# GpSimd's products of a layer in two instructions, each waited for by itself

## The diff under test

Each of GpSimd's two product instructions becomes two: tiles 0 and 1 in the first, and in the second tiles 2 and 3 (layer 1) or tile 2 (layer 2). Each raises the layer's semaphore by one. TensorE waits ahead of tile 0 for the first and ahead of tile 2 for the second. The two other waits on that semaphore, of SyncE and of ScalarE, count two for a step. Buffers, tiles and order are otherwise as they were.

```diff
+POOL_PARTS = {1: ((0, 2), (2, 2)), 2: ((0, 2), (2, 1))}
...
-                    sp.wait_ge(pool_full[2], s)
+                    sp.wait_ge(pool_full[2], 2 * s)
...
-                nc.gpsimd.tensor_tensor(
-                    pool_prod[layer][:, :, :, :],
-                    s_sb[layer][:, :, :].unsqueeze(2).broadcast_to([P, 2, n, CH]),
-                    rep_tiles(s, t, n), ALU.mult).then_inc(pool_full[layer], 1)
+                for at, width in POOL_PARTS[layer]:
+                    nc.gpsimd.tensor_tensor(
+                        pool_prod[layer][:, :, at:at + width, :],
+                        s_sb[layer][:, :, :].unsqueeze(2).broadcast_to([P, 2, width, CH]),
+                        rep_tiles(s, t + at, width), ALU.mult).then_inc(pool_full[layer], 1)
...
-                        pe.wait_ge(pool_full[layer], s + 1)
                         for j in range(n):
+                            if j % 2 == 0:
+                                pe.wait_ge(pool_full[layer], 2 * s + j // 2 + 1)
...
-                    act.wait_ge(pool_full[layer], s)
+                    act.wait_ge(pool_full[layer], 2 * s)
```

## The program it belongs to

```python
e = jnp.stack([tbl_0[ids[:, 0]], ..., tbl_31[ids[:, 31]]], axis=1)      # (2048, 32, 16)
x0 = xk = e
for W in (W0, W1, W2):                                                  # (32, hk, 64)
    xk = relu(einsum('bmd,bhd,mhk->bkd', x0, xk, W))
    outs.append(sum(xk, axis=2))
z = concatenate(outs, axis=1)
h = concatenate([z, dense_ctx], axis=1)
h = maximum(h @ W_top1 + b_top1, 0)
h = maximum(h @ W_top2 + b_top2, 0)
y = h @ W_top3
```

## The kernel as it stood

| what | before |
|---|---|
| median of 3 runs | 1289.43 us (1288.3 to 1289.97) |
| the profiled execution, its own time | 1288.96 us |
| its span in the profile | 1287.2 us |
| TensorE busy | 1135.4 us (88%) |
| VectorE busy | 1106.8 us (86%) |
| ScalarE busy | 859.1 us (67%) |
| GpSimd busy | 987.1 us (77%) |
| of that, 32 products of layer 1 | 286.5 us |
| of that, 32 products of layer 2 | 216.5 us |
| of that, 512 gathers | 485.2 us |

### One profiled run, no edit

The page is one execution under the profiler, slowest core; times in us unless marked ns, Lnnn a source line. Parts: engine busy times, 40 slices in busy tenths (PEclk is TensorE's granted clock), DMA queues, the critical chain, the costliest instruction groups (busy, mean ns, idle before and its releaser), DMA issues.

```text
span 1287.2 us, 13650 instructions
## 1 busy us (share of the span) xinstructions
PE 1135.4 (88%) x5136; PEld 388.8 (30%) x5136; DVE 1106.8 (86%) x409; ACT 859.1 (67%) x861; POOL 987.1 (77%) x582
## 2 busy tenths in 40 slices
PE   0158999999999999999999999999999999999898
PEld 0012333333333333333333333333333333333243
DVE  0057999999999999999999999999999999999800
ACT  0145887777777778777777777778777777776342
POOL 7788888888888888888888888888888887444200
PEclk9989999999999999999999999999999999999999
DMA  2353443333334444433433344443333334333000
GB/s 49 104 203 103 154 153 131 114 136 143 140 112 155 154 153 154 153 120 108 146 144 123 135 152 154 155 155 128 114 136 143 136 115 153 150 150 104 27 7 0
DMA packets 44185, 162.96 MB, mean 127 GB/s; under 512 B 14580, under 2 KB 26612, under 8 KB 31816
## 3 DMA queue, kind: packets, MB, share of 16 engines
q1 hardware_dynamic: 27736, 157.87, 32.0%
q0 software_dynamic: 16384, 4.23, 3.0%
HBM read 142.64 MB, written 19.41 MB: 126 GB/s over the span
## 4 chain that ended last, share of the span: by engine, by line
POOL 31%; PE 26%; ACT 24%; issue 12%; DMA 3%; DVE 2%; SPq 1%; ACTq 0%; DVEq 0%; POOLq 0%
PE acc L391 21%; POOL pool_prod L291 19%; POOL emb L270 12%; ACT x_sb L510 9%; ACT s_sb L522 6%; ACT emb L486 4%; ACT x0t L495 2%; DMA rows_dram<-x0t 2%; ACT x_ps L531 2%; DVE slot L330 2%; PE s_ps L467 1%; DMA rep_a<-rows_dram 1%; SPq L175 1%; PE x_ps L467 1%; PE tr L467 1%
## 5 line engine op out<-in xcount | busy, mean ns | idle before, releaser
L391 PE MATMUL acc<-slot,w_sb 128*64 128x512 f32 x3840 | 856.5, 598 | 42.4 <-DVE slot L330 42.2
L270 POOL DMA_INDIRECT emb<-in_tbl,ids_sb x512 | 485.2, 948 | 152.8 <-issue 151.0
L391 PEld LDWEIGHTS acc<-slot,w_sb 128*64 128x64 f32 x3840 | 272.9, 138 | 593.3 <-issue 530.2
L330 DVE TENSOR_TENSOR slot<-x_ps,rep_a 128x3072 f32<-128x3072 f32 (+1 forms) x128 | 355.2, 2816 | 6.4 <-ACT x_ps L531 3.9
L291 POOL TENSOR_TENSOR pool_prod<-s_sb,rep_a 128x4096 f32<-128x4096 f32 x32 | 286.5, 8952 | 49.7 <-ACT s_sb L522 49.3
L522 ACT ACTIVATE s_sb<-x_sb 32x1024 f32<-32x1024 f32 x256 | 270.0, 1055 | 4.1
L510 ACT ACTIVATE x_sb<-acc 64x512 f32<-64x512 f32 x256 | 151.6, 592 | 169.0 <-PE acc L391 166.1
L330 DVE TENSOR_TENSOR slot<-s_ps,rep_a 128x3072 f32<-128x3072 f32 (+2 forms) x98 | 222.2, 2295 | 35.8 <-PE acc L391 16.4
L391 PE MATMUL acc<-pool_prod,w_sb 128*64 128x512 f32 x896 | 206.0, 599 | 53.1 <-POOL pool_prod L291 53.1
L330 DVE TENSOR_TENSOR slot<-tr,rep_a 128x3072 f32<-128x3072 f32 (+1 forms) x62 | 172.7, 2816 | 67.9 <-DMA rep_a<-rows_dram 56.9
L291 POOL TENSOR_TENSOR pool_prod<-s_sb,rep_b 128x3072 f32<-128x3072 f32 x32 | 216.5, 6765 | 14.4 <-ACT s_sb L522 14.4
(11 more groups left out here) (40 smaller groups left out, 163.3 us busy)
## 6 DMA issues: line engine op xcount, KB each, us to landing
rep_a<-rows_dram SPq DMA_DIRECT2D x32, 1536.0 KB, 5.7
rep_b<-rows_dram SPq DMA_DIRECT2D x32, 1536.0 KB, 6.0
rep_a<-rows_dram SPq DMA_DIRECT2D x32, 1024.0 KB, 8.0
rows_dram<-x0t SPq DMA_DIRECT2D x128, 128.0 KB
emb<-in_tbl,ids_sb POOLq DMA_INDIRECT x512
w_sb<-in_W SPq DMA_DIRECT2D x2, 512.0 KB, 4.7
rows_dram<-x0t SPq DMA_DIRECT2D x32, 32.0 KB
z_dram<-z SPq DMA_DIRECT2D x16, 64.0 KB, 3.6
```

The source lines that it names most:

```text
L270: nc.gpsimd.indirect_dma_start(emb[i % 2][:, m, :], None, tables[m][:, :], bass.IndirectOffsetOnAxis(ap=ids_sb[:, i % IDS, m:m + 1], axis= ...
L330: nc.vector.tensor_tensor(slots[n % NSLOT][:, :, 0:width, :], x[:, :, :].unsqueeze(2).broadcast_to([P, 2, width, CH]), rep_tiles(s, t, wid ...
L391: last = nc.tensor.matmul(bank[H * c:H * c + H, :], weight, moving[:, c, :], start=start, stop=stop)
```

## On the chip

About level: a run takes 0.47% more time than it did.

The change takes 1294.56 us (median of 5 runs, 1294.03 to 1296.97) against 1288.43 us for the kernel before, run beside it (5 runs, 1288.25 to 1289.97): ratio 1.0047, 95% interval 1.0032 to 1.0062. It is slower by 6.1 us. The profiled execution took 1294.12 us, its span is 1292.3 us, 5.1 us above the span before. What follows accounts for these 5.1 us. The profiled execution before was 0.5 us longer than the median before, and the one after 0.4 us shorter than the median after, so the last microsecond lies within the spread of the executions and no trace shows it.

The account below looks back on a forecast made before the run. GpSimd's gapless 35.58 us cycle was taken to set the pace in 27 of 32 steps, VectorE behind the gathers. The sum was 1289.4 + 9 - 2.6 = 1296 us, 8 times in 10 between 1291 and 1300.

Parts of the forecast that it names:

- TensorE's wait of 1.88 us for layer 1's tiles: Layer 1 tiles would leave TensorE some 1.7 us sooner, shortening nothing while GpSimd gathers, in 27 of 32 steps.
- An additional instruction costs GpSimd 0.14 to 0.2 us: GpSimd's products up to the last gather: 55 extra instructions add 7.7 to 11 us, say 9.
- About 1.6 us come back: Behind the gathers, where the last step that waits for GpSimd hands over: a gain of about 1.6 us.
- About 1 us comes back at the last layer 2: Behind the gathers, at the last layer 2, whose tiles TensorE takes first: a gain of about 1 us.
- The way to the other side: GpSimd's cycle unchanged, fixed 0.2 us hidden, near 1287 us; chances: faster by over 0.2% 0.11, within 0.2% 0.13.
- The other explanation that the profile offered, TensorE's clock: Experiments' rival: GpSimd's longer cycle is slack; TensorE's wait in two pieces and falling clock cost the time; no chance given.

## Looking back

### Why the prediction was right in its mechanism and off in two terms

The main cause: GpSimd sets the pace of 27 of the 32 steps, with a cycle (layer 1's product, layer 2's product, 16 gathers) that has no wait for another engine in it, and the change gives it two more instructions in each. The cycle grew from 35.58 to 35.80 us, and when the last gather was out GpSimd's next product started 6.78 us later than before; the kernel got 6.1 us slower (1288.43 to 1294.56 us). The runs show it from both sides, against 1288.95 us for the kernel before beside them: with the two instructions but a single wait of TensorE the kernel took 1296.15 us; with an instruction for each tile, 1305.95 us; and with GpSimd's cycle made 2.18 us shorter by leaving one tile's product out it took 1263.85 us with one instruction for layer 1's tiles and 1262.40 us with two, the same within the scatter of the executions, so there the split cost nothing.

Point by point, as it was forecast (1296 us, 1291 to 1300):

- *TensorE's wait of 1.88 us for layer 1's tiles is real but nothing is won by shortening it, since GpSimd waits for nobody.* Right. After the change TensorE was through with the four tiles 10.91 us after GpSimd began them and not after 12.50, and the cycle still went by GpSimd. A wait at which all others fall in with the pacemaker isn't time to be had.
- *An additional instruction costs GpSimd 0.14 to 0.2 us, 55 of them 7.7 to 11, say 9 us.* The mechanism was right, the size too high; this is the term that was off most. Between GpSimd's first product and that of step 28 there were 995.82 us after (82.59 to 1078.41) and 989.20 before (82.43 to 1071.63), 6.6 us for 55 instructions, 0.12 each. The part that doesn't depend on size was 0.17 to 0.19 us, near the 0.2 read from two sizes, but the second part starts 0.05 us before the end of the first, and the 16 gathers of a cycle took 0.03 us less than before. So the measured 6.6 us lie below even the lower bound, 7.7 us, which had taken off such an overlap once; the forecast chose a value in the middle.
- *About 1.6 us come back where the last step that waits for GpSimd hands over.* Right: 6.78 us late at GpSimd's product, 5.20 us late when TensorE goes on. With the two instructions but one wait for both TensorE went on from the same tiles 6.71 us late.
- *About 1 us comes back at the last layer 2, whose tiles TensorE takes first.* Wrong. In the kernel before TensorE was busy with the layer ahead until 1204.89 us (1193.56 and 11.33), and GpSimd's product, begun at 1198.03, was done at 1204.79, so there was hardly a wait to shorten. After the change TensorE took these tiles up 11.16 us after it had begun the layer ahead and not 11.38, 0.2 us sooner, and lost that right behind them, where it waits for VectorE's slot: 3.73 us before, 3.96 after. The forecast took the order of TensorE's work for a wait without asking when TensorE got there.
- *The way to the other side, that the fixed part hides behind the neighbours and the kernel ends at 1287 us.* It didn't: about a third of it is hidden (0.12 of 0.17 to 0.19 us is left), the rest is in the cycle.

The two errors, 9 for 6.6 and 2.6 for 1.6, went opposite ways. That the sum came so near, 1296 us forecast and 1294.56 measured, is in part luck: the measured terms give 5.0 us, the medians 6.1.

The other explanation that the profile offered, TensorE's clock, doesn't hold for the change. After it TensorE's rest is in two pieces, and up to 860 us, every fourth cycle or so, a stretch of 20 us shows a granted clock of 0.91 and not 1.00: part of it was spent at the lower of the two levels, 1.2 GHz (0.50 of full speed from 695 to 698 us). Just ahead of one of these falls TensorE had stood 2.09 us for the second part; the eight matmuls after it took 2.53 us where those of another cycle took 1.94, and the next 36 took 9.05 and not 7.89, together 1.75 us. GpSimd's products around it started at 648.69, 684.50 and 720.27 us, 35.81 and 35.77 apart, and TensorE's rests in the next two cycles were 0.39 and 1.22 us and not 2.09: the loss was taken from TensorE's slack. The clock's share also doesn't follow the loss: with an instruction for each tile the mean granted clock was 0.984, much as with the change (0.985), and the loss 17.0 us and not 6.1. The run with a single wait says nothing against the clock, since its clock fell as often, with a mean of 0.987. There the clock did cost time once: a fall at 1051.59 us, one cycle ahead of the hand-over, left VectorE 8.22 us behind the kernel before, and it was still 7.60 us behind when it took over the pace, where GpSimd's delay alone had TensorE 6.71 us late. So about 0.9 us of that execution's loss are the clock's. In the traces a fall was free where more cycles at GpSimd's pace followed it.

In the Trainium skill, the page "Perfetto Trace Analysis", section "Identifying the Most-Contended Engine", goes for VectorE, ScalarE and GpSimd by the share of busy time and would have the engine with the highest share optimized first. This case's trace differs: from 600 to 900 us before, VectorE was busy 291.88 us and GpSimd 259.89, and GpSimd set the pace. What its share leaves out is the 0.30 us between two gathers, 15 times in a cycle, and 0.16 us ahead of the first; nothing else of its queue ran in them. Here the measurement decides.

Open: the last microsecond between the 5.1 us that the traces account for and the 6.1 us of the medians, and what decides at which rests TensorE's clock falls.

### What to carry to other kernels

Before a wait is shortened, ask whether the engine that is waited for has a gap anywhere in its own cycle; add up the cycle from start to start, issue gaps included, not its busy share. If it has none, as here, less work on it helps, and cutting its work into finer pieces adds their fixed parts to every cycle. Where the producer had slack the finer pieces cost nothing here, but they gained nothing either, since VectorE set the pace; the one gain, 1.6 us, came once, at the place where the pace goes over to another engine.

### What the runs showed of the hardware that had not been expected

- GpSimd's product of 1024, 2048, 3072 and 4096 elements a partition took 2377, 4570, 6765 and 8952 ns: a straight line of about 2190 ns for 1024 elements, with 0.17 to 0.2 us that don't depend on size. Back to back an additional instruction cost 0.12 us (two for one in each layer) to 0.14 us (one for each tile). The Trainium skill, page "GPSIMD Engine Reference", section "Elementwise — side-by-side cycle accounting", gives 4497 ns for an addition of 2048 elements in fp32; the 4570 ns of the product here agree within 2%.
- The Trainium skill, the same page "GPSIMD Engine Reference", section "Instruction dispatch", says that a core inside GpSimd takes up the next instruction as soon as its own share of the last is done. The trace agrees as far as it goes: two parts of 4570 ns took 9.09 us together, 0.05 us less than their sum. It doesn't show GpSimd's inner cores.
- TensorE's clock fell at some of the rests. In the profiled execution before, rests up to 1.91 us, in one piece, left it at 1.00 through the steps. After the change a rest of 2.09 us went ahead of a fall, while 2.08 us in step 28 went ahead of none; with a single wait, so with the rest in one piece, a rest of 2.12 us went ahead of a fall and one of 2.11 us a cycle earlier of none. What decides it was not tried. The falls of the change cost nothing, since TensorE had slack; one ahead of the last hand-over, with a single wait, cost some 0.9 us.
